# A four-layer graph stack: the key bias in the key weights' load, the vector block loaded later, four filling products, new orders

### What does this kernel compute?

```python
def layer0(x, adj, Wq, bq, Wk, bk, Wv, bv):
    query, key, value = x @ Wq.T + bq, x @ Wk.T + bk, x @ Wv.T + bv
    weight = adj * exp(query @ key.T)
    return weight / weight.sum(axis=2, keepdims=True) @ value

x = layernorm(x + layer0(x, adj, ...))   # attention over neighbours
x = layernorm(x + layer1(x, adj, ...))   # additive attention, powers 0 to 2 of the transition, relu
x = layernorm(x + layer2(x, adj, ...))   # hypergraph convolution twice, relu and layer norm between
x = layernorm(x + layer3(x, adj, ...))   # neighbours' mean beside x, one product, relu
```

### What was edited?

The key bias comes as a column of the key weights' load (258 instead of 256 columns per row tile), and the block of small vectors, now without it, is loaded behind the four xT tiles instead of first. xT of graph 3 is loaded ahead of adjT of graph 0. The value weights are staged in another buffer, since the wider key weights fill the old one. `bias_product` and `fold_biases` no longer wait for the vector block. Four products of ones with ones, whose result nobody reads, stand between `fold_biases` and `v` of graph 0. The step lists of all four engines are laid anew.

```diff
+FILL = 4
 PE_ORDER = """
-    warm_up:0 fold_score:0 fold_biases:0 v:01 t:0 v:2 sT:0 t:1 v:3 t:2 sT:1 pv:0 t:3 gram:0 sT:2 fold_layer1:0 pv:1
-    drow:0 sT:3 x1T:0 gram:1 pv:2 y2:0 drow:1 siT:0 gram:2 x1T:1 pv:3 y10:0 drow:2 y2:1 x1T:2 sum_layer2:0 siT:1
+    warm_up:0 fold_score:0 fold_biases:0 fill:0 v:012 t:01 sT:0 v:3 t:2 sT:1 pv:0 t:3 sT:2 fold_layer1:0 gram:0 pv:1
+    sT:3 drow:0 gram:1 x1T:0 pv:2 y2:0 siT:0 gram:2 pv:3 drow:1 y10:0 x1T:1 drow:2 y2:1 x1T:2 z1:0 siT:1
...
 ACT_ORDER = """
-    xT_hi:0 value_hi:0 score_hi:0 xT_hi:12 v_hi:01 t_hi:0 xT_hi:3 HTb:0 eT:0 v_hi:2 t_hi:1 pT_hi:0 layer1_hi:0
+    xT_hi:0 value_hi:0 xT_hi:1 score_hi:0 xT_hi:2 v_hi:0 xT_hi:3 v_hi:12 t_hi:0 HTb:0 t_hi:1 eT:0 v_hi:3 pT_hi:0
...
 DVE_ORDER = """
-    start:0 layer1_aw:0 bias_product:0 value_lo:0 score_col:0 score_cols:0 score_lo:0 v_lo:0 HT:01 binv:01 t_lo:0
+    start:0 bias_product:0 value_lo:0 score_col:0 score_cols:0 score_lo:0 v_lo:0 HT:0 v_lo:1 binv:0 v_lo:2 HT:1
...
 POOL_ORDER = """
-    xT_lo:0123 xb:0 pT:0 pT_lo:0 pT:1 xb:1 norm0:0 pT_lo:1 pT:2 pT_lo:2 norm0:1 xb:2 pT:3 pT_lo:3 norm0:2 T:0 xb:3
+    xT_lo:012 xb:0 xT_lo:3 pT:0 pT_lo:0 xb:1 pT:1 pT_lo:1 norm0:0 pT:2 pT_lo:2 xb:2 pT:3 norm0:1 pT_lo:3 xb:3 T:0
...
-        st_wk, st_vT = two(stage[0], 0), two(stage[0], DT * D)
+        st_wkb = stage[0][:, 0:DT * DY].rearrange("p (k n) -> p k n", n=DY)
+        st_wk, bk_col = st_wkb[:, :, 0:D], st_wkb[:, :, D]
+        st_vT = w_bc[3][:, :, :]
...
-            packed("ld_cols", cols[:, 0:LOADED], "cols")
-            packed("ld_score", flat(st_wk), "Wkey")
+            packed("ld_score", flat(st_wkb), "Wkeyb")
             packed("ld_score", flat(st_wqb), "Wqb")
             load(xT, "xT", 0, ld_xT)
             packed("ld_value", flat(st_vT), "WvT")
             load(xT, "xT", 1, ld_xT)
             load(xT, "xT", 2, ld_xT)
+            load(xT, "xT", 3, ld_xT)
+            packed("ld_cols", cols[:, 0:LOADED], "cols")
             load(adj, "adjT", 0, ld_A)
-            load(xT, "xT", 3, ld_xT)
...
             def bias_product(_):
 
                 dve.wait_ge(w["ld_score"], DMA * 2)
-                dve.wait_ge(w["ld_cols"], DMA)
...
+            def fill(_):
+
+                for _ in range(FILL):
+                    pe.matmul(ps[1][:, 1, 0:P], ones[:, :], ones[:, :], start=True, stop=True)
+
             def fold_biases(_):
 
                 pe.wait_ge(w["ld_score"], DMA * 2)
-                pe.wait_ge(w["ld_cols"], DMA)
```

More of the change, by code:

```diff
@@ L33 @@
 DMA = 16
+FILL = 4
 PE_ORDER = """
-    warm_up:0 fold_score:0 fold_biases:0 v:01 t:0 v:2 sT:0 t:1 v:3 t:2 sT:1 pv:0 t:3 gram:0 sT:2 fold_layer1:0 pv:1
-    drow:0 sT:3 x1T:0 gram:1 pv:2 y2:0 drow:1 siT:0 gram:2 x1T:1 pv:3 y10:0 drow:2 y2:1 x1T:2 sum_layer2:0 siT:1
-    z1:0 y2:2 gram:3 siT:2 y10:1 drow:3 z2:0 x1T:3 spread_layer2:0 y10:2 z1:1 y2:3 z1:2 siT:3 uT:0 z2:1 y10:3 z2:2
-    z1:3 h:0 uT:1 z2:3 h:1 uT:2 y:0 h:2 uT:3 y:1 h:3 u2:0 y:23 x3T:0 u2:1 yb:0 ya:0 u2:2 ag:0 x3T:1 u2:3 yb:1 x3T:2
@@ L41 @@
-    ya:1 yb:2 x3T:3 ag:1 ya:2 yb:3 ag:2 ya:3 ag:3 ag_end:0
+    warm_up:0 fold_score:0 fold_biases:0 fill:0 v:012 t:01 sT:0 v:3 t:2 sT:1 pv:0 t:3 sT:2 fold_layer1:0 gram:0 pv:1
+    sT:3 drow:0 gram:1 x1T:0 pv:2 y2:0 siT:0 gram:2 pv:3 drow:1 y10:0 x1T:1 drow:2 y2:1 x1T:2 z1:0 siT:1
+    sum_layer2:0 y2:2 gram:3 siT:2 y10:1 z2:0 drow:3 z1:1 x1T:3 y10:2 y2:3 spread_layer2:0 siT:3 z1:2 z2:1 y10:3
+    z2:2 uT:0 z1:3 uT:1 h:0 z2:3 h:1 uT:2 y:0 h:2 uT:3 y:1 h:3 u2:0 y:23 x3T:0 u2:1 yb:0 ya:0 u2:2 ag:0 x3T:1 u2:3
@@ L42 @@
+    yb:1 x3T:2 ya:1 yb:2 x3T:3 ag:1 ya:2 yb:3 ag:2 ya:3 ag:3 ag_end:0
 """
 ACT_ORDER = """
-    xT_hi:0 value_hi:0 score_hi:0 xT_hi:12 v_hi:01 t_hi:0 xT_hi:3 HTb:0 eT:0 v_hi:2 t_hi:1 pT_hi:0 layer1_hi:0
-    v_hi:3 eT:1 HTb:1 t_hi:2 HTb:2 G_hi:0 pT_hi:1 eT:2 t_hi:3 x1:0 drow:0 pT_hi:2 adj_sum:0 x1T_hi:0 G_hi:1 eT:3
-    x1:1 adj_sum:1 drow:1 pT_hi:3 zs:0 y2_hi:0 G_hi:2 e1:0 x1T_hi:1 x1:2 adj_sum:2 y1:0 drow:2 T_hi:0 layer2_w1_hi:0
-    HTb:3 x1T_hi:2 zs:1 y2_hi:1 e1:1 x1:3 w1_hi:0 G_hi:3 zs:2 adj_sum:3 y2_hi:2 e1:2 drow:3 layer3_hi:0 y1:1
@@ new lines @@
+    t_hi:2 layer1_hi:0 eT:1 HTb:1 layer2_w1_hi:0 t_hi:3 pT_hi:1 eT:2 G_hi:0 adj_sum:0 x1:0 pT_hi:2 drow:0 x1T_hi:0
+    eT:3 HTb:2 G_hi:1 pT_hi:3 zs:0 y2_hi:0 G_hi:2 e1:0 adj_sum:1 x1:1 drow:1 T_hi:0 y1:0 x1T_hi:1 x1:2 drow:2
+    x1T_hi:2 adj_sum:2 zs:1 y2_hi:1 HTb:3 e1:1 G_hi:3 y2_hi:2 T_hi:1 w1_hi:0 x1:3 y1:1 layer3_hi:0 drow:3 zs:2
+    adj_sum:3 x1T_hi:3 e1:2 x2:0 y1:2 T_hi:2 w1_hi:1 x2_hi:0 zs:3 y2_hi:3 e1:3 w1_hi:2 T_hi:3 y1:3 x2:1 x2_hi:1
+    u_hi:0 layer2_w2_hi:0 w1_hi:3 x2:2 u_hi:1 x2_hi:2 r:0 sq:0 r_hi:0 r:1 u_hi:2 x2:3 x2_hi:3 r_hi:1 sq:1 yf_hi:0
@@ L52 @@
+    r:2 r_hi:2 u_hi:3 sq:2 aT_hi:0 r:3 sq:3 r_hi:3 yf_hi:1 x3:0 x3T_hi:0 yf_hi:2 yb_hi:0 aT_hi:12 yf_hi:3 x3:1
+    x3T_hi:1 x3:2 x3T_hi:2 yb_hi:1 own:0 x3:3 own:1 x3T_hi:3 yb_hi:23 own:2 aT_hi:3 own:3 outp:0123
 """
 DVE_ORDER = """
-    start:0 layer1_aw:0 bias_product:0 value_lo:0 score_col:0 score_cols:0 score_lo:0 v_lo:0 HT:01 binv:01 t_lo:0
-    v_lo:1 HT:23 v_lo:2 binv:2 t_lo:1 layer1_lo:0 v_lo:3 z0:0 stats0:0 t_lo:2 binv:3 layer1_bias:0 dinv:0 G_lo:0
-    layer1_folded:0 t_lo:3 z0:1 stats0:1 adeg:0 x1T_lo:0 dinv:1 G_lo:1 z0:2 scol:0 stats0:2 y2_lo:0 adeg:1 dinv:2
@@ new lines @@
+    t_lo:0 HT:2 binv:12 t_lo:1 layer1_aw:0 v_lo:3 t_lo:2 layer1_lo:0 z0:0 stats0:0 t_lo:3 layer1_folded:0 dinv:0
+    G_lo:0 z0:1 layer1_bias:0 stats0:1 adeg:0 x1T_lo:0 z0:2 scol:0 G_lo:1 dinv:1 y2_lo:0 G_lo:2 dinv:2 stats0:2
+    adeg:1 layer2_gamma:0 x1T_lo:1 y0:0 HT:3 scol:1 z0:3 x1T_lo:2 binv:3 w1:0 layer2_sums:0 y2_lo:1 scol:2 stats0:3
+    G_lo:3 y2_lo:2 dinv:3 adeg:2 y0:1 h1:0 stats1:0 adeg:3 x1T_lo:3 w1:1 y0:2 scol:3 layer2_folded:0 y2_lo:3 w1:2
+    h1:1 stats1:1 y0:3 h1:2 u:0 stats1:2 w1:3 u:1 h1:3 stats1:3 sqs:0 u:2 r_lo:0 x2b:0 hstat:0 yf:0 r_lo:1 sqs:1 u:3
@@ L62 @@
+    x2b:123 hstat:1 r_lo:2 sqs:2 z3:0 stats3:0 sqs:3 yf:1 r_lo:3 hstat:2 yf:2 hstat:3 x3T_lo:0 z3:1 yf:3 stats3:1
+    yb_lo:0 z3:2 stats3:2 x3T_lo:1 z3:3 stats3:3 x3T_lo:2 yb_lo:1 z4:0 yb_lo:2 x3T_lo:3 z4:1 yb_lo:3 z4:23 z4_end:0
+    outp:3
 """
 POOL_ORDER = """
-    xT_lo:0123 xb:0 pT:0 pT_lo:0 pT:1 xb:1 norm0:0 pT_lo:1 pT:2 pT_lo:2 norm0:1 xb:2 pT:3 pT_lo:3 norm0:2 T:0 xb:3
-    T_lo:0 norm0:3 layer2_w1_lo:0 T:1 w1_lo:0 T:2 layer3_lo:0 T_lo:1 norm1:0 T_lo:2 x2_lo:0 w1_lo:1 T:3 w1_lo:2
-    T_lo:3 norm1:1 layer2_w2_lo:0 u_lo:0 x2_lo:1 norm1:2 w1_lo:3 u_lo:1 x2_lo:2 norm1:3 r_lo:0 u_lo:2 x2_lo:3
@@ L67 @@
-    norm2:0 r_lo:1 u_lo:3 yf_lo:0 norm2:1 r_lo:23 norm3:0 norm2:2 yf_lo:1 norm2:3 yf_lo:2 aT_lo:0 norm3:1 yf_lo:3
-    norm3:2 aT_lo:1 norm3:3 norm4:0 aT_lo:2 norm4:1 aT_lo:3 norm4:23 norm4_end:0
+    xT_lo:012 xb:0 xT_lo:3 pT:0 pT_lo:0 xb:1 pT:1 pT_lo:1 norm0:0 pT:2 pT_lo:2 xb:2 pT:3 norm0:1 pT_lo:3 xb:3 T:0
+    norm0:2 T_lo:0 layer2_w1_lo:0 T:1 norm0:3 w1_lo:0 T_lo:1 layer3_lo:0 norm1:0 T:2 T_lo:2 w1_lo:1 x2_lo:0 T:3
+    w1_lo:2 norm1:1 T_lo:3 x2_lo:1 norm1:2 u_lo:0 w1_lo:3 u_lo:1 x2_lo:2 layer2_w2_lo:0 r_lo:0 norm1:3 u_lo:2
@@ L69 @@
+    norm2:0 x2_lo:3 r_lo:1 u_lo:3 yf_lo:0 norm2:1 aT_lo:0 r_lo:23 norm3:0 norm2:2 yf_lo:1 norm2:3 yf_lo:2 norm3:1
+    aT_lo:1 yf_lo:3 norm3:23 norm4:0 aT_lo:23 norm4:123 norm4_end:0
 """
@@ L110, in build_graph_stack @@
         bqbk, e_const, dots = sb("bqbk", [P, 1]), sb("e_const", [P, 1]), sb("dots", [P, 6])
-        LOADED = 2 + 4 + 2 + 2 * HT_ + HT_ + 1
+        LOADED = 4 + 2 + 2 * HT_ + HT_ + 1
         cols = sb("cols", [P, LOADED + 6])
[L114 to L119, removed]
+        awj_col, awi_col, abv_col = [cols[:, at:at + DT] for at in (0, 2, 4)]
+        awji = cols[:, 0:4].rearrange("p (c k) -> p k c", c=2)
+        gb_cols = cols[:, 6:6 + 2 * HT_].rearrange("p (c k) -> p k c", c=2)
+        gam_col, b1_col, ab_col = cols[:, 6:6 + HT_], cols[:, 14:14 + HT_], cols[:, 18:19]
+        aw_sum = cols[:, 19:21]
+        w2_cols = cols[:, 21:21 + 2 * DT].rearrange("p (t c) -> p t c", c=2)
         feat = each("feat", [P, 2, 2, 256], F32R)
@@ L1263, in _ @@
             walk(PE_ORDER, dict(
-                warm_up=warm_up, fold_score=fold_score, fold_biases=fold_biases, fold_layer1=fold_layer1, sum_layer2=sum_layer2,
+                warm_up=warm_up, fill=fill, fold_score=fold_score, fold_biases=fold_biases, fold_layer1=fold_layer1, sum_layer2=sum_layer2,
                 spread_layer2=spread_layer2, v=v, t=t, sT=sT, pv=pv, gram=gram, drow=drow, x1T=x1T, y2=y2, siT=siT, y10=y10,
@@ L1284, in rows @@
         return np.broadcast_to(v, (P, v.size))
-    bq = a["L0_gnn_Wq_b"][:, None]
+    bq, bk = a["L0_gnn_Wq_b"][:, None], a["L0_gnn_Wk_b"][:, None]
     Wk = tiled(a["L1_gnn_Wk"])
     weights = {
-        "Wkey": tiled(a["L0_gnn_Wk_w"]), "Wqb": tiled(np.concatenate([a["L0_gnn_Wq_w"], bq, np.zeros_like(bq)], axis=1)),
+        "Wkeyb": tiled(np.concatenate([a["L0_gnn_Wk_w"], bk, np.zeros_like(bk)], axis=1)),
+        "Wqb": tiled(np.concatenate([a["L0_gnn_Wq_w"], bq, np.zeros_like(bq)], axis=1)),
```

(2 more changed lines are left out.)

### Where does the old version spend its time?

The page is one execution under the profiler, slowest core; times in us unless marked ns, Lnnn a source line. Parts: engine busy times, 40 slices in busy tenths (PEclk is TensorE's granted clock), DMA queues, the critical chain, the costliest instruction groups (busy, mean ns, idle before and its releaser), DMA issues.

```text
span 138.2 us, 2829 instructions; the slowest of 8 cores (136.2 to 138.2 us)
## 1 busy us (share of the span) xinstructions
PE 126.7 (92%) x978; PEld 122.6 (89%) x978; DVE 103.2 (75%) x341; ACT 95.1 (69%) x200; POOL 87.4 (63%) x116
## 2 busy tenths in 40 slices
PE   6477999999999999999999999999999999999910
PEld 6468999899989999889989999999999999999810
DVE  1023797799899856779998747947698787999991
ACT  3034499899899799956867289958595446677350
POOL 4035257377769499397799978576845885614641
PEclk9995999999999999999999999999999999999998
DMA  5799999910000004000000000000000000002042
GB/s 86 203 309 301 320 320 357 300 53 2 5 2 0 0 5 151 1 0 0 7 0 0 0 0 5 0 0 2 5 0 0 0 5 0 2 0 81 0 149 79
DMA packets 5342, 9.50 MB, mean 69 GB/s; under 512 B 720, under 2 KB 2128, under 8 KB 5328
## 3 DMA queue, kind: packets, MB, share of 16 engines
q1 hardware_dynamic: 5328, 9.32, 21.6%
HBM read 8.27 MB, written 1.05 MB: 67 GB/s over the span
## 4 chain that ended last, share of the span: by engine, by line
PE 73%; DVE 6%; issue 6%; DMA 4%; POOL 4%; ACT 2%; SPq 1%; POOLq 0%; DVEq 0%; ACTq 0%
PE ps L959 32%; PE ps L966 16%; PE ps L947 12%; DMA rest<-in_WvT 4%; PE ps L1237 3%; PE ps L1107 3%; POOL feat L309 2%; PE ps L972 2%; PE ps L1100 1%; PE ps L1095 1%; DVE wk_lo L680 1%; ACT wk_hi L436 1%; DVE ps L905 1%; PE ps L1205 1%; POOL wide L349 1%
## 5 line engine op out<-in xcount | busy, mean ns | idle before, releaser
L315 POOL TENSOR_TENSOR sm<-sm,minus_half 128x2 f32<-128x2 f32 (+1 forms) x16 | 10.9, 684 | 11.8 <-DVE sm L718 11.1
L309 POOL TENSOR_TENSOR feat<-rest,feat 128x512 fp32r<-128x512 f32 x12 | 15.5, 1295 | 2.9 <-ACT feat L416 2.9
L309 POOL TENSOR_TENSOR feat<-wide,feat 128x512 fp32r<-128x512 f32 x4 | 5.1, 1281 | 12.8 <-ACT feat L416 12.8
L721 DVE TENSOR_TENSOR val<-ps,val 128x512 fp32r<-128x512 f32 x12 | 8.2, 686 | 3.6 <-ACT val L416 3.6
L947 PE MATMUL ps<-wk_hi,feat 128*128 128x512 f32 x32 | 10.9, 401 | 0.0
L959 PE MATMUL ps<-val,edge 128*128 128x258 f32 x64 | 9.2, 286 | 0.0
L416 ACT ACTIVATE feat<-rest 128x512 fp32r<-128x512 f32 x12 | 7.4, 626 | 2.6 <-DVE rest L810 2.5
L416 ACT ACTIVATE val<-ps 128x512 fp32r<-128x512 f32 x12 | 7.2, 599 | 2.8 <-PE ps L966 2.8
L959 PE MATMUL ps<-feat,edge 128*128 128x256 f32 x64 | 9.1, 285 | 0.0
L558 ACT ACTIVATE wide<-ps,cols 128x256 f32<-128x256 f32 x16 | 6.2, 471 | 3.4 <-PE ps L966 3.4
L959 PEld LDWEIGHTS ps<-val,edge 128*128 128x128 f32 x64 | 8.2, 189 | 0.3 <-issue 0.2
(11 more groups left out here) (206 smaller groups left out, 474.4 us busy)
## 6 DMA issues: line engine op xcount, KB each, us to landing
wide<-in_xT SPq DMA_DIRECT2D x4, 256.0 KB, 6.1
adjT<-in_adjT SPq DMA_DIRECT2D x4, 256.0 KB, 8.1
wide<-in_x SPq DMA_DIRECT2D x4, 256.0 KB, 10.6
wide<-in_adj SPq DMA_DIRECT2D x4, 256.0 KB, 12.8
out_x<-bufa SPq DMA_DIRECT2D x8, 128.0 KB, 1.8
rest<-in_aVT_Wk SPq DMA_DIRECT2D x1, 512.0 KB, 8.7
rest<-in_Wk SPq DMA_DIRECT2D x1, 512.0 KB, 9.9
st_w<-in_W1T SPq DMA_DIRECT2D x1, 512.0 KB, 10.6
```

The costliest lines, as they stand in the source:

```text
L309: pool.tensor_tensor(lo, full, hi.bitcast(F32), ALU.subtract).then_inc(s[done], 1)
L315: pool.tensor_tensor(rstd[g][:, ts], veps[g][:, ts], minus_half[:, ts], ALU.pow).then_inc(s["rs"], 1)
L721: dve.tensor_tensor(lo, full, hi.bitcast(F32), ALU.subtract).then_inc(s[done], 1)
```

### How long did it take before?

| what | value |
|---|---|
| median of 3 runs | 140.96 us (139.34 to 141.74) |
| the profiled execution's own time | 139.98 us |
| its span, slowest core (core 6) | 138.2 us |
| spans of cores 0 to 7 | 137.6, 136.2, 137.8, 137.2, 136.7, 137.5, 138.2, 136.6 us |
| busy: PE, DVE, ACT, POOL | 126.7, 103.2, 95.1, 87.4 us |

### What was predicted before the run?

The prediction took TensorE to bound the kernel, busy almost without a gap from 11 us on. Start 0.3 plus clock 1.0, with nothing for order, gave 1.3 us: 140.96 to 139.6 us, range 138.2 to 141.3.

### What happened to the run time?

The edit cost 3.3% of the run time.

The changed kernel took 146.61 us (144.48 to 151.93), the kernel before 140.64 us (139.34 to 141.74); the ratio is 1.033, 95% interval 1.018 to 1.048. It is slower, by 2 to 5%. The profiled execution took 145.15 us with a span of 143.3 us on core 6; the spans of cores 0 to 7 are 139.3, 140.9, 138.8, 138.6, 141.5, 141.7, 143.3 and 138.7 us. Ratios, and mean spans given further down, leave out slow executions, two of the four here, in which one die ran at a lower clock or the time was over 1.5% above the fastest of that kernel.

The account below looks back on a forecast made before the run.

Parts of the forecast that it names:

- The start comes 0.3 us earlier, since the vector block no longer delays the value weights' load: Before v of graph 0: the vector block, loaded behind the xT tiles, no longer delays the WvT load; 0.3 us gained.
- The four filling products keep the clock at full speed: In the 1.64 us wait before v of graph 0: four products take 1.6 us, and the clock should stay at 1.00.
- That clock is worth 1.0 us on the slowest core: First products of v: half clock loses about 1.5 us on core 6; 1.0 counted, since other cores become the slowest.
- the 1.3 us of the sum: Whole kernel: predicted gain, 0.3 us from the earlier start plus 1.0 us from the full clock.
- start term: Start of TensorE's dense stretch: 0.3 us gained by loading the vector block later.
- clock term: First products of v: 1.0 us gained on the slowest core by keeping the clock at full level.
- The new order can win little and lose some tenths; I count nothing: Behind 16 us: gaps total about 1 us, so new orders win little, may lose some tenths; counted as nothing.
- The way to the other side: TensorE waits for a low part or late adjT, three or four of 0.3 to 0.5 us; ends at 141.6 us.

### Why was the prediction wrong?

The forecast was 139.6 us, slightly faster than the 140.96 us it started from; the change takes 146.61 us in the median, and the ratio to the kernel before is 1.033. The cause of the largest part is the new step lists: they put VectorE's small steps beside GpSimd's passes (elementwise instructions of some 1.3 us over 512 columns), and such a step then ends only with the pass, 1.2 us where it takes 0.16 us alone. With the same lists and the small steps rewritten so that they are not held, the ratio was 0.999.

- **"The start comes 0.3 us earlier, since the vector block no longer delays the value weights' load"**: right in kind, mis-sized. The first product of v (graph 0's value product) moved from 10.71 to 9.99 us in the median of the cores. How much of the 0.7 us is the load was not tested.
- **"The four filling products keep the clock at full speed"**: right. Four of eight cores ran v at half clock before and none after, and the fill fits in the wait (1.14 us, not 1.6).
- **"That clock is worth 1.0 us on the slowest core"**: borne out by the kernel before, and then lost to the same cause as the rest. In the kernel before, the four cores at half clock in v took 120.6 to 120.9 us from the first product of v to the last product, the four at full clock 119.5 to 119.6 us, so the clock is worth 1.0 to 1.3 us on a core. With the new start and the old lists all eight were at full clock and took 120.6 us or more, because TensorE waited 1.2 to 1.5 us, instead of 0.23, for the low part of v of graph 0: in front of it VectorE had small sums on the vector block, which now comes later, and on six cores GpSimd held two of them to about 1.2 us each. That kernel ran at 0.989 of the time before, while the mean span of a core fell only from 137.2 to 137.0 us. So the 1.3 us of the sum lay near that kernel's gain by luck: its start term was too small, and its clock term was used up by a wait that the sum does not have.
- **"The new order can win little and lose some tenths; I count nothing"**: this is the step that failed. The first half is sound, since TensorE had only some 0.4 to 0.6 us of waits left to win between 14 and 64 us. The second half took the small gaps as a sign that little could be lost, when they only said that little could be won. With the lists alone changed the kernel ran at 1.034. In the whole change TensorE's waits in that stretch were 2.2 to 4.6 us, and VectorE's instructions there took 4.8 to 9.3 us longer than alone, 1.9 us before.
- **The way to the other side** named TensorE's waits for a low part, which came, but it had three or four of 0.3 to 0.5 us and an end at 141.6 us. The longest was 1.8 us, on four cores, and what makes a low part late, VectorE being held, is not in it.

That the holding is the cause, and not the order of the products, was shown by keeping the lists and all results and rewriting only the small steps, so that each has one column and at most one SBUF tensor as input, a second operand being a scalar that the instruction reads through a pointer. A sum of two single columns took 1.21 us beside a pass and its rewritten form 0.21 us. The kernel went from 1.033 to 0.999, and the mean span of a core from 140.2 to 137.8 us (137.2 before). From the other side, cutting GpSimd's addition of the value bias to 2 of 256 columns, a pass that TensorE did not wait for, gave 1.011, and leaving out five small sums of VectorE, with their work, gave 1.005.

One part of the change helped the lists to do it. The small vectors' load went behind the xT tiles and the sums on them from VectorE's idle start to 22.7 us; on core 6 the last two then took 1.15 and 1.21 us, held. Before, they had run from 2.4 us on in 0.16 us each. With the old lists and those sums directly behind the folded weights they were held too, at 11 to 14 us, and made TensorE wait 1.2 to 1.5 us; only the earlier start and the full clock hid this (0.989). So the later load is not free by itself: it takes small steps from a time when GpSimd is idle to one when it is busy.

The Trainium skill bears on this in the page "SBUF — State Buffer", section "Who interferes with whom": a VectorE instruction with two SBUF inputs contends with a GpSimd instruction that reads SBUF, whichever comes second waits for the whole of the other, and one with at most one SBUF input outside the two-port modes does not contend. By that rule the trace agrees: a sum of two SBUF tensors of one column (L664) took 1.21 us behind the start of a pass; with a pointer scalar in place of the second, 0.21 us. The page "Advanced Engine Details and Errata", section "2x-2p Requirements", ties the two-port mode to source and destination in SBUF and to counts that are even, or odd, above one and equal. The traces agree as far as they go: a tensor_scalar on two columns of SBUF (L720) took 1.15 us behind a pass, and of the 193 one-column instructions that began during a pass none took over 0.22 us. No run here tests an odd count above one.

Holding explains the largest part, not all. With the small steps rewritten the new lists ran at 0.999, the old ones, with the new start, at 0.989. VectorE was then still held 2.2 to 3.4 us, mostly in two larger instructions, behind which TensorE waited some 0.2 us each at most. TensorE's waits common to all cores (0.6 us for ScalarE's high part of x1T, 0.4 us for the column of siT) belong to that rest, and so does ScalarE standing up to 2.3 us on a load, at the high part of layer 2's first weights. Where, with the rewritten steps, GpSimd's bias pass was cut and two more sums were left out, TensorE waited 1.3 to 1.4 us behind that stand on two cores, and the kernel ran at 1.011, no faster. To move that step back did not help: 1.038 alone, 1.015 with the rewritten steps; the earlier ScalarE brought VectorE's two 256-column sums behind GpSimd's passes on all cores. How large that stand is by itself stays open. So do some 1.4 us of core 6, which the sum of its waits does not cover: its stretch from the first product of v to the last grew by 5.6 us, 4.2 us of it in waits, while the loss by half clock, some 1.6 us, is as large as before, only at 41 to 45 us instead of 11 to 14.

### What carries over to other kernels?

Small gaps of the busiest engine bound what a new order can win, and say nothing of what it can lose. Before laying VectorE's and GpSimd's lists anew, mark VectorE's steps with two SBUF inputs, and its tensor_scalar, copy and cast steps on two SBUF columns, and look which pass of GpSimd each will fall beside; the tiny ones cost a whole pass, and can be written one column at a time with a pointer scalar. In a profile the sign is one line of code whose instructions take 0.16 us here and 1.2 us there, with an end that coincides with GpSimd's.

A load that is moved later moves the small steps that read it. Look for what GpSimd does at their new time before the move is counted as free; here that used up the 1.0 to 1.3 us that a better clock had given. And choose the stretch in which waits and holds are summed so that it takes in the first products: this wait's cause stood ahead of 14 us.

### What did the runs show of the hardware?

Whether a VectorE step falls beside a GpSimd pass differs from core to core with the same code. In one execution of the change VectorE's two 256-column sums took 0.95 us on four cores and 2.9 us on the other four; the first four had spans of 138.6 to 139.3 us, the others 140.9 to 143.3 us. Before, all eight took 0.84 us for the pair, and the spans lay within 2.0 us.

TensorE's clock can fall to half after a single wait. On cores 1, 5 and 6 of the change the granted clock fell to 0.50 for about 3.4 us after a wait of 1.8 us near 40 us; on core 4 with the same wait it stayed at 1.00. With only ScalarE's step moved back all eight cores had this wait, and the clock fell behind it on five. With the rewritten steps it fell after a wait of 0.92 us on core 4; with the sums left out and the bias pass cut besides, after 1.39 us on core 4 and 1.33 us on core 6. The same code thus differs between cores by 1.0 to 1.3 us, mainly by this: four cores of the kernel before, at half clock in v, took 120.6 to 120.9 us from the first product of v to the last, and the four at full clock 119.5 to 119.6 us.
